# Reordering the copies and products around the first pairs of images in a fused attention and MLP block on eight cores

## The chip, the cores and the metric

The kernel runs on the 8 cores of one Trainium2 chip, 4 on each of its two dies. Every core has 16 of the 128 images and all parameters, and no core talks to another. The metric is the device time of the slowest core, in microseconds (us).

## The reference

For x of shape (128, 512, 14, 14), with 4 heads of 128 channels:

```
out   = batchnorm(x, bn1)
qkv   = dsconv(out, w_qkv_dw, w_qkv_pw)      # depthwise 3x3, then 512 -> 1536 pointwise
q, k, v = split(qkv); k, v = bilinear_to_7(k), bilinear_to_7(v)     # 14x14 -> 7x7
attn  = softmax((q @ k.T + bias) * SCALE)    # 196 x 49 for each image and head
o     = dsconv(attn @ v, w_out_dw, w_out_pw) + x
return relu(batchnorm(o, bn2)) @ w_mlp + o
```

All is float32.

## The kernel before

**Blocks and pairs.** A core's 16 images go through the first depthwise convolution in five blocks: blocks 0 and 1 of two images, blocks 2 to 4 of four. Channels lie on the partitions as four tiles t of 128. Attention works on pairs of images p = 0 to 7: block 0 is pair 0, block 1 pair 1, block 2 pairs 2 and 3, and so on. The second convolution and the output products come after it for four images at a time.

**First convolution of a block n.** `norm(n, t)` (ScalarE) writes the normalised x, `first_tap1(n, t)` (ScalarE) the first of nine taps into a PSUM accumulator, and `conv(1, n, u)` (VectorE) adds the other eight taps for the two tiles of half u, tap by tap and tile by tile in turn; the last tap writes `y_stage`. `take_y(n, t)` (ScalarE, line 667) copies y from there for the scores. `bilinear(n, t)` (GpSimd, lines 938, 941 and 949) waits for that copy in a block of four images, then makes the 7x7 grid `yb` in three instructions.

**Keys to scores.** `keys(n, k)` (TensorE, line 402) multiplies `yb` by the key weights; for block 2 these are two tiles of 8 matmuls, of which the first takes tiles s = 0 to 3 of `yb` in order and waits for each. `values(p)` (line 417), `back(n, k)` (line 433, eight tiles in block 2) and `scores(p, i)` (line 450) follow. ScalarE copies each result out of PSUM: `take_k` (675), `take_v` (681), `take_a` (692). These products share two banks of `mm_ps`, and a product waits until the one two before it has been copied. `high_yb(p)` (ScalarE) and `low_yb(p)` (GpSimd) split `yb` in a high and a low part for the values.

**Attention.** After the softmax, `turn(p, hp)` (TensorE, 463) transposes the probabilities of two heads, `take_pt(p, hp)` (ScalarE, 703) copies them out, `attend(p, hp)` (TensorE, 474) multiplies by the values into `att_ps`, and `take_pv(p, hp)` (ScalarE, 716, two instructions) copies that into `o_pad`. There is one `att_ps`, so `attend` waits for the `take_pv` of the one before it.

**Second convolution.** `first_tap2(m, t)` (ScalarE, 647) writes its first tap, `conv(2, m, u)` (VectorE, 840) adds eight more. `first_tap2(0, 0)` and `(0, 1)` need `take_pv` of heads pair 0 for pairs 0 and 1; both also need the accumulator of the same place in the convolution before, which is free when its last tap is done.

**Filling products.** `busy(k)` (TensorE, 363) multiplies an identity matrix by itself, 98x392, into the bank that comes next. Nothing reads it.

**Weights.** `high_weights(c)` (ScalarE, 753) and `low_weights(c)` (GpSimd, 990) split chunks of the value, output and MLP weights; `load_res` (SyncE) waits for all twelve low parts.

**Order.** No scheduler decides anything: each engine has its order written out as a list of such calls, and waits on semaphores in that order. The change rewrites parts of three of these lists. VectorE's and SyncE's lists stay. On VectorE, ahead of the place: `conv(1, 2, 1)`, then `conv(2, 0, 0)`, then `conv(2, 0, 1)` with `add_bias(2)` near its end.

Of the kernel before, what the change touches and what calls it, by code (L numbers as in the profile page):

```python
# [104 lines left out]
def build(nc, x, params, bias_in, w_q, w_k, w_v, w_out, w_mlp, out):  # L105
    with ExitStack() as ctx:
# [228 lines left out]
        def _(pe):  # L335
# [130 lines left out]
            def attend(p, hp):  # L466

                wait_taken(pe, "V", p, 0)
                wait_taken(pe, "PT", p, hp)
                open_pair("PV", p, hp)  # L470
                for h in range(2):
                    for i in range(2):
                        head = 2 * hp + h
                        last = nc.tensor.matmul(att_ps[:, i, HW * h:HW * (h + 1)],  # L474
                                                v_sb[JP * i:JP * i + J, p % 2, DH * head:DH * (head + 1)],
                                                pt_sb[JP * i:JP * i + J, head, :], start=True, stop=True)
                        if h:
                            last.then_inc(pv_ready, 1)
# [42 lines left out]
            mlp(0, 0); attend(3, 1); mlp(0, 1); attend(3, 0); mlp(0, 2); out_product(1, 3); mlp(0, 3)
            run(keys, 3, 0, 2); back(3, 0); run(mlp, 1, 0, 2); run(back, 3, 1, 3); mlp(1, 2); run(back, 3, 3, 8)
            run(scores, 4, 0, 2); mlp(1, 3); values(4); run(out_product, 2, 0, 3); scores(5, 0); turn(4, 0)
            out_product(2, 3); turn(4, 1); scores(5, 1); out_product(3, 0); attend(4, 1); values(5)
            run(out_product, 3, 1, 4); attend(4, 0); turn(5, 0); mlp(2, 0); attend(5, 0); turn(5, 1)
            run(mlp, 2, 1, 3); attend(5, 1); mlp(2, 3); run(keys, 4, 0, 2); run(back, 4, 0, 3); run(mlp, 3, 0, 3)
            run(back, 4, 3, 8); run(scores, 6, 0, 2); values(6); run(scores, 7, 0, 2); run(turn, 6, 0, 2); values(7)
            out_product(4, 0); attend(6, 1); out_product(4, 1); attend(6, 0); turn(7, 0); mlp(3, 3); turn(7, 1)
            attend(7, 0); run(out_product, 4, 2, 4); out_product(5, 0); attend(7, 1); run(out_product, 5, 1, 4)
            run(mlp, 4); run(out_product, 6); run(mlp, 5); run(out_product, 7, 0, 3); run(mlp, 6); out_product(7, 3)  # L530
            busy(28); busy(29); busy(30); run(mlp, 7)


        @block.sync
# [67 lines left out]
        def _(act):  # L602
# [167 lines left out]
            run(first_tap1, 2, 0, 2); high_weights(5); high_weights(6); take_k(1, 0); take_y(1, 2); high_weights(7)  # L770
            run(take_a, 1, 0, 2); exp(0); take_a(1, 2); take_y(1, 3); take_a(1, 3); high_weights(8); take_pt(0, 0)
            run(norm, 2, 2, 4); run(first_tap1, 2, 2, 4); take_pt(0, 1); take_v(0); high_yb(1); take_y(2, 0); exp(1)
            take_pv(0, 0); take_y(2, 1); take_v(1); take_pv(0, 1); take_pt(1, 0); take_pv(1, 0)
            run(first_tap2, 0, 0, 2); take_y(2, 2); take_pt(1, 1); high_weights(9); take_y(2, 3); high_yb(2)
            take_k(2, 0); take_pv(1, 1); norm(3, 0); take_k(2, 1); high_weights(10); run(first_tap2, 0, 2, 4)
            take_v(2); run(take_a, 2, 0, 8); high_yb(3); high2(0, 0); high_weights(11); norm(3, 1); high2(0, 1)
            run(first_tap1, 3, 0, 2); high2(0, 2); take_v(3); high2(0, 3); exp(2); run(take_out, 0, 0, 2)
            take_pt(2, 0); relu(0, 0); take_pt(2, 1); highh(0, 0); take_out(0, 2); take_pv(2, 1); relu(0, 1)
            highh(0, 1); exp(3); take_out(0, 3); run(norm, 3, 2, 4); run(first_tap1, 3, 2, 4); take_out(1, 0)
# [140 lines left out]
        def _(pool):  # L920
# [186 lines left out]
```

## Time and profile before

| | |
|---|---|
| median of 3 runs | 337.61 us (337.56 to 337.72) |
| the profiled execution | 338.36 us |
| its spans, first to last instruction | 332.5 to 336.6 us over the cores; core 3 the longest |
| busy on core 3 | TensorE 316.0, VectorE 273.4, ScalarE 193.8, GpSimd 228.4 us |
| chain that ended last on core 3 | TensorE 58%, VectorE 18%, GpSimd 11%, ScalarE 5%, issue 5% |

Times inside the profile count from a core's first instruction. PE is TensorE, PEld its weight loads, DVE VectorE, ACT ScalarE, POOL GpSimd. The clock is the granted clock of TensorE as a share of 2.4 GHz. Each float32 matmul shows as two records. A row's idle in square brackets is the idle time just ahead of its first instruction and what ended it. Starts of successive instructions on one engine lie a little closer than durations, since they overlap by some 0.1 us.

### The profile page before, as it was taken

How to read it: one execution, taken by the hardware profiler on the slowest of the kernel's cores; microseconds unless marked ns; L12 is line 12 of the kernel's file. 1: busy time of each engine (PE TensorE's matmuls, PEld its weight loads, DVE VectorE, ACT ScalarE, POOL GpSimd, SP SyncE). 2: the span in 40 equal slices, each digit the busy share in tenths (PEclk: the TensorE clock that was granted, in tenths of full speed). 3: DMA queues.
4: the chain of work that ended last, by engine and by line, in shares of the span. 5: the costliest groups of instructions: out<-in, count | busy, mean ns of one | idle time of the engine just before them, and what ended most of it. 6: DMA issues, size and time to landing. Idle time of an engine off the chain costs nothing.

```text
span 336.6 us, 4947 instructions; the slowest of 8 cores (332.5 to 336.6 us)
## 1 busy us (share of the span) xinstructions
PE 316.0 (94%) x1730; PEld 277.1 (82%) x1730; DVE 273.4 (81%) x354; ACT 193.8 (58%) x345; POOL 228.4 (68%) x218
## 2 busy tenths in 40 slices
PE   5999989976999998979999999999999999999996
PEld 2559977534989897868899988989988999999976
DVE  4999979999699998999999999899951399980212
ACT  4477375651675379567664676766244766756230
POOL 6488717898316748999435979856479286988450
PEclk9999999998799999999999999999999999999999
DMA  7996100330103500041830200000330112423322
GB/s 175 226 308 202 53 20 1 79 54 27 48 0 74 142 3 1 0 121 48 215 120 0 74 24 2 2 0 24 104 113 26 48 43 59 132 58 95 97 72 95
DMA packets 17464, 25.14 MB, mean 75 GB/s; under 512 B 5694, under 2 KB 14112, under 8 KB 17184
## 3 DMA queue, kind: packets, MB, share of 16 engines
q1 hardware_dynamic: 17440, 24.82, 26.8%
q8 instruction: 14, 0.23, 0.3%
q14 instruction: 10, 0.08, 0.1%
HBM read 18.40 MB, written 6.42 MB: 74 GB/s over the span
## 4 chain that ended last, share of the span: by engine, by line
PE 58%; DVE 18%; POOL 11%; ACT 5%; issue 5%; DMA 1%; POOLq 0%; SPq 0%; ACTq 0%; DVEq 0%
PE mm_ps L486 21%; DVE conv_ps L840 15%; PE att_ps L450 9%; PE mm_ps L402 7%; PE mm_ps L433 7%; PE mm_ps L417 4%; PE mm_ps L386 4%; PE mm_ps L363 3%; DVE y_stage L840 2%; POOL y_stage L938 2%; PE att_ps L474 2%; POOL h_lo L979 1%; POOL res L974 1%; POOL o_lo L955 1%; DMA res<-x 1%
## 5 line engine op out<-in xcount | busy, mean ns | idle before, releaser
L840 DVE SCALAR_TENSOR_TENSOR conv_ps<-o_pad,par,conv_ps 128x784 f32<-128x784 f32 (+1 forms) x140 | 110.1, 869 | 14.7 <-ACT conv_ps L647 14.2
L840 DVE SCALAR_TENSOR_TENSOR conv_ps<-x_pad,par,conv_ps 128x784 f32<-128x784 f32 x84 | 80.5, 1026 | 1.5 <-ACT conv_ps L639 1.5
L486 PE MATMUL mm_ps<-h_hi,wm_hi 128*128 128x392 f32 x128 | 45.4, 354 | 2.2 <-ACT z_sb L747 1.2
L486 PE MATMUL mm_ps<-o_hi,wo_hi 128*128 128x392 f32 x128 | 44.9, 351 | 0.6 <-POOL o_lo L955 0.3
L450 PE MATMUL att_ps<-a_sb,y_sb 128*98 128x196 f32 x256 | 44.4, 330 | 0.9 <-ACT a_sb L692 0.9
L974 POOL TENSOR_TENSOR res<-z_sb,res 128x392 f32<-128x392 f32 x32 | 32.7, 1026 | 17.3 <-ACT z_sb L728 12.9
L486 PE MATMUL mm_ps<-h_hi,wm_lo 128*128 128x392 f32 x128 | 43.7, 341 | 0.0
L486 PE MATMUL mm_ps<-o_lo,wo_hi 128*128 128x392 f32 x128 | 43.6, 341 | 0.0
L486 PE MATMUL mm_ps<-o_hi,wo_lo 128*128 128x392 f32 x128 | 43.6, 340 | 0.0
L486 PE MATMUL mm_ps<-h_lo,wm_hi 128*128 128x392 f32 x128 | 43.6, 340 | 0.0
L450 PEld LDWEIGHTS att_ps<-a_sb,y_sb 128*98 128x98 f32 x256 | 41.8, 165 | 2.1 <-ACT a_sb L692 1.6
L955 POOL TENSOR_TENSOR o_lo<-y_stage,o_hi 128x784 fp32r<-128x784 f32 (+1 forms) x20 | 28.5, 1429 | 15.9 <-ACT o_hi L656 15.9
L979 POOL TENSOR_TENSOR h_lo<-z_sb,h_hi 128x392 fp32r<-128x392 f32 x32 | 32.5, 1026 | 4.7 <-ACT h_hi L742 4.7
L938 POOL TENSOR_TENSOR y_stage<-y_stage,par 128x784 f32<-128x784 f32 (+1 forms) x18 | 26.3, 1463 | 7.9 <-DVE y_stage L840 5.4
L402 PE MATMUL mm_ps<-yb,wk 128*128 128x196 f32 (+1 forms) x160 | 27.7, 333 | 4.1 <-POOL yb L949 4.1
L402 PEld LDWEIGHTS mm_ps<-yb,wk 128*128 128x128 f32 x160 | 26.4, 208 | 6.1 <-POOL yb L949 5.2
L363 PE MATMUL mm_ps<-ident 128*98 128x392 f32 x62 | 25.9, 549 | 4.2 <-POOL ident L1002 4.0
L733 ACT ACTIVATE z_sb<-res,bn_shift,bn_scale 128x392 f32<-128x392 f32 x32 | 22.5, 707 | 11.4 <-POOL res L974 11.3
L433 PE MATMUL mm_ps<-k_sb,wq 128*128 128x196 f32 (+1 forms) x160 | 27.0, 314 | 1.5 <-issue 1.3
L433 PEld LDWEIGHTS mm_ps<-k_sb,wq 128*128 128x128 f32 x160 | 22.8, 190 | 6.3 <-issue 3.8
L486 PEld LDWEIGHTS mm_ps<-h_hi,wm_hi 128*128 128x128 f32 x128 | 24.0, 188 | 4.0 <-ACT z_sb L747 1.9
L879 DVE TENSOR_TENSOR res<-mm_ps,res 128x392 f32<-128x392 f32 x8 | 4.5, 567 | 27.6 <-PE mm_ps L486 27.6
(83 smaller groups left out, 628.1 us busy)
## 6 DMA issues: line engine op xcount, KB each, us to landing
res<-x SPq DMA_DIRECT2D x32, 196.0 KB, 3.6
out<-res SPq DMA_DIRECT2D x32, 196.0 KB, 2.1
x_in<-x SPq DMA_DIRECT2D x12, 392.0 KB, 5.2
x_in<-x SPq DMA_DIRECT2D x8, 196.0 KB, 4.9
wk<-w_k SPq DMA_DIRECT2D x1, 1024.0 KB, 8.5
res<-w_v SPq DMA_DIRECT2D x4, 256.0 KB, 7.1
res<-w_out SPq DMA_DIRECT2D x4, 256.0 KB, 5.7
wq<-w_q SPq DMA_DIRECT2D x1, 1024.0 KB, 8.7
```

The costliest lines, as they stand in the source:

```text
L363: nc.tensor.matmul(mm_ps[0:HALF, m % 2, 0:4 * HALF], ident[:, :], often, start=True, stop=True)
L386: last = nc.tensor.matmul(to[:, 0:images * HW], diagonals(t)[:, P * step:P * (step + 1)], inner(x_tile(n, t), images, dy, dx, 0, H), start ...
L402: last = nc.tensor.matmul(to[:, h * images * J:(h + 1) * images * J], wk[:, s, heads * k + h, :], yb[:, s, img % G:img % G + images, 0:J], ...
L433: last = nc.tensor.matmul(to[:, images * J * h:images * J * (h + 1)], wq[:, heads * half + h, s, :], k_sb[:, heads * half + h, at:at + ima ...
L450: last = nc.tensor.matmul(att_ps[0:HALF, i, HW * half:HW * (half + 1)], y_columns(n, s)[:, at:at + HALF], a_sb[:, s, (2 * p + i) % G, :], ...
L486: last = nc.tensor.matmul(to[:, 0:PAIR], w[name][:, at:at + P], r(s), start=(s == 0 and m == 0), stop=(s == T - 1 and m == 2))
L733: nc.scalar.activation(z_sb[:, u % 2, t, :], res[:, u % 2, t, :], ACT.Relu, bias=bn_shift[:, T + t:T + t + 1], scale=bn_scale[:, T + t:T + ...
L840: nc.vector.scalar_tensor_tensor(out=dst, in0=inner(pad, images, dy, dx, r0, rows), scalar=taps[:, 9 * t + step:9 * t + step + 1], in1=acc ...
L938: nc.gpsimd.tensor_tensor(by_row(bil, images), y, weights, ALU.mult).then_inc(bil_step, 1)
L955: nc.gpsimd.tensor_tensor(o_columns(o_lo, m, t), pixels(y_stage[:, t % 2, 0:G * rows * W], G), o_columns(o_hi, m, t).bitcast(F32), ALU.sub ...
L974: nc.gpsimd.tensor_tensor(res[:, u % 2, t, :], z_sb[:, u % 2, t, :], res[:, u % 2, t, :], ALU.add).then_inc(r_done, 1)
L979: nc.gpsimd.tensor_tensor(h_lo[:, t, :], z_sb[:, u % 2, t, :], h_hi[:, t, :].bitcast(F32), ALU.subtract).then_inc(loh_done, 1)
```

## The change

TensorE: both `attend` of pair 1 come right behind the two turned products, with one `busy` between them, and eleven `busy` behind them ahead of the keys of block 2. There were seven in that stretch, so five more in all. ScalarE: `take_pt(1, 1)` moves up beside `take_pt(1, 0)`; `take_y(2, 2)` moves ahead of `first_tap2(0, 0)`; `take_pv(1, 1)` and `norm(3, 0)` move up; `high_weights(10)` and `first_tap2(0, 2)` move behind the second `take_k`, the latter also behind `take_v(2)`, with `take_a(2, 0)` between it and `first_tap2(0, 3)`. GpSimd: `low_weights(7)` moves behind `low_yb(2)`.

```diff
@@ TensorE
-            run(turn, 1, 0, 2); busy(21); busy(22); attend(1, 0); busy(23); busy(24); busy(25); attend(1, 1); busy(26)
-            busy(27); run(keys, 2, 0, 2); values(2); run(back, 2, 0, 8); run(scores, 2, 0, 2); values(3)
+            run(turn, 1, 0, 2); attend(1, 0); busy(21); attend(1, 1); busy(22); busy(23); busy(24); busy(25); busy(26)
+            busy(27); busy(28); busy(29); busy(30); busy(31); busy(32); run(keys, 2, 0, 2); values(2)
...
@@ ScalarE
-            take_pv(0, 0); take_y(2, 1); take_v(1); take_pv(0, 1); take_pt(1, 0); take_pv(1, 0)
-            run(first_tap2, 0, 0, 2); take_y(2, 2); take_pt(1, 1); high_weights(9); take_y(2, 3); high_yb(2)
-            take_k(2, 0); take_pv(1, 1); norm(3, 0); take_k(2, 1); high_weights(10); run(first_tap2, 0, 2, 4)
-            take_v(2); run(take_a, 2, 0, 8); high_yb(3); high2(0, 0); high_weights(11); norm(3, 1); high2(0, 1)
+            take_pv(0, 0); take_y(2, 1); take_v(1); take_pv(0, 1); run(take_pt, 1, 0, 2); take_pv(1, 0); take_y(2, 2)
+            run(first_tap2, 0, 0, 2); take_pv(1, 1); take_y(2, 3); high_weights(9); norm(3, 0); high_yb(2)
+            run(take_k, 2, 0, 2); high_weights(10); take_v(2); first_tap2(0, 2); take_a(2, 0); first_tap2(0, 3)
+            run(take_a, 2, 1, 8); high_yb(3); high2(0, 0); high_weights(11); norm(3, 1); high2(0, 1)
@@ GpSimd
-            low_weights(7); run(bilinear, 2, 2, 4); low_yb(2); low_weights(8); low_weights(9); low_weights(10)
+            run(bilinear, 2, 2, 4); low_yb(2); low_weights(7); low_weights(8); low_weights(9); low_weights(10)
```

On TensorE, the stretch from the turned probabilities of pair 1 (line 463) to the values of pair 2 (line 417), as a difference:

```order
 L463 MATMUL mm_ps<-ident,s_sb 128x98 x8
-L363 MATMUL mm_ps<-ident 98x392 x2
-L474 MATMUL att_ps<-pt_sb,v_sb 128x196 x4
-L363 MATMUL mm_ps<-ident 98x392 x3
-L474 MATMUL att_ps<-pt_sb,v_sb 128x196 x4
-L363 MATMUL mm_ps<-ident 98x392 x2
+L474 MATMUL att_ps<-pt_sb,v_sb 128x196 x4
+L363 MATMUL mm_ps<-ident 98x392
+L474 MATMUL att_ps<-pt_sb,v_sb 128x196 x4
+L363 MATMUL mm_ps<-ident 98x392 x11
 L402 MATMUL mm_ps<-yb,wk 128x196 x16
```

The two attention products now stand with one filling product between them, and the fill stands in one piece ahead of the keys.

On ScalarE, before, from the first turned copy of pair 1 to the last copy of y of block 2:

```order
L703 ACTIVATE pt_sb<-mm_ps 128x392
L716 ACTIVATE o_pad<-att_ps 128x2x14x14 x2
L647 ACTIVATE conv_ps<-o_pad,par 128x784 x2
L667 ACTIVATE y_sb<-y_stage 128x784
L703 ACTIVATE pt_sb<-mm_ps 128x392
L753 ACTIVATE wm_hi<-res 128x512
L667 ACTIVATE y_sb<-y_stage 128x784
```

And in the change:

```order
L703 ACTIVATE pt_sb<-mm_ps 128x392 x2
L716 ACTIVATE o_pad<-att_ps 128x2x14x14 x2
L667 ACTIVATE y_sb<-y_stage 128x784
L647 ACTIVATE conv_ps<-o_pad,par 128x784 x2
L716 ACTIVATE o_pad<-att_ps 128x2x14x14 x2
L667 ACTIVATE y_sb<-y_stage 128x784
```

The second turned copy is up, and one copy of y stands ahead of the two first taps.

On ScalarE a little further on, before, from the second copy of the keys of block 2:

```order
L675 ACTIVATE k_sb<-mm_ps 128x392
L753 ACTIVATE wm_hi<-res 128x512
L647 ACTIVATE conv_ps<-o_pad,par 128x784 x2
L681 ACTIVATE v_sb<-mm_ps 113x512
L692 ACTIVATE a_sb<-mm_ps 128x2x4x49 x8
```

And in the change:

```order
L675 ACTIVATE k_sb<-mm_ps 128x392 x2
L753 ACTIVATE wm_hi<-res 128x512
L681 ACTIVATE v_sb<-mm_ps 113x512
L647 ACTIVATE conv_ps<-o_pad,par 128x784
L692 ACTIVATE a_sb<-mm_ps 128x2x4x49
L647 ACTIVATE conv_ps<-o_pad,par 128x784
L692 ACTIVATE a_sb<-mm_ps 128x2x4x49 x7
```

The first taps of tiles 2 and 3 now stand behind the copy of the values, and a copy of the `back` products stands between them.

## Rows read from the trace of the kernel before

**Rows 1.** Spans and mean granted clock by core, three of the eight.

```profile
core 1: 332.9 us, clock 0.993
...
core 3: 336.6 us, clock 0.990
...
core 7: 333.0 us, clock 1.000
```

**Rows 2.** Timeline of VectorE: core 3 three rows, then core 7.

```profile
73.10 13.28 DVE L840 SCALAR_TENSOR_TENSOR conv_ps<-o_pad,par,conv_ps 128x784 f32<-128x784 f32 x14
86.29 1.96 DVE L840 SCALAR_TENSOR_TENSOR y_stage<-o_pad,par,conv_ps 128x784 f32<-128x784 f32 x2
91.31 13.28 DVE L840 SCALAR_TENSOR_TENSOR conv_ps<-o_pad,par,conv_ps 128x784 f32<-128x784 f32 x14 [3.06 <-ACT conv_ps L647]
...
88.22 6.69 DVE L840 SCALAR_TENSOR_TENSOR conv_ps<-o_pad,par,conv_ps 128x784 f32<-128x784 f32 x7
```

**Rows 3.** Timeline of VectorE much later, core 3 then core 7.

```profile
301.40 0.62 DVE L840 SCALAR_TENSOR_TENSOR y_stage<-o_pad,par,conv_ps 128x392 f32<-128x392 f32 x1 [0.26 <-POOL o_lo L955]
313.57 0.56 DVE L879 TENSOR_TENSOR res<-mm_ps,res 128x392 f32<-128x392 f32 x1 [11.54 <-PE mm_ps L486]
...
298.35 0.62 DVE L840 SCALAR_TENSOR_TENSOR y_stage<-o_pad,par,conv_ps 128x392 f32<-128x392 f32 x1 [0.26 <-POOL o_lo L955]
309.94 0.57 DVE L879 TENSOR_TENSOR res<-mm_ps,res 128x392 f32<-128x392 f32 x1 [10.97 <-PE mm_ps L486]
```

**Rows 4.** Timeline of ScalarE, core 3: start, duration, line, tiles, idle ahead.

```profile
71.12 0.93 ACT L716 ACTIVATE o_pad<-att_ps 128x392 f32<-128x392 f32 x2 [2.51 <-PE att_ps L474]
72.14 1.85 ACT L647 ACTIVATE conv_ps<-o_pad,par 128x784 f32<-128x784 f32 x2
73.93 0.84 ACT L667 ACTIVATE y_sb<-y_stage 128x784 f32<-128x784 f32 x1
74.68 0.48 ACT L703 ACTIVATE pt_sb<-mm_ps 128x392 f32<-128x392 f32 x1
...
81.88 0.53 ACT L761 ACTIVATE yb_hi<-yb 128x392 fp32r<-128x392 f32 x1 [5.46 <-POOL yb L949]
...
90.36 1.75 ACT L647 ACTIVATE conv_ps<-o_pad,par 128x784 f32<-128x784 f32 x2
92.22 0.60 ACT L681 ACTIVATE v_sb<-mm_ps 113x512 f32<-113x512 f32 x1
92.89 0.50 ACT L692 ACTIVATE a_sb<-mm_ps 128x392 f32<-128x392 f32 x1
```

**Rows 5.** Timeline of TensorE, core 3 five rows, then core 7.

```profile
68.67 1.56 PE L363 MATMUL mm_ps<-ident 128*98 128x392 f32 x4 [0.25 <-ACT pt_sb L703]
70.16 0.93 PE L474 MATMUL att_ps<-pt_sb,v_sb 49*128 49x196 f32 x8
...
75.25 0.93 PE L474 MATMUL att_ps<-pt_sb,v_sb 49*128 49x196 f32 x8 [2.01 <-ACT pt_sb L703]
...
77.52 1.38 PE L402 MATMUL mm_ps<-yb,wk 128*128 128x196 f32 x6
81.84 7.57 PE L402 MATMUL mm_ps<-yb,wk 128*128 128x196 f32 x26 [2.95 <-POOL yb L949]
...
81.75 4.58 PE L402 MATMUL mm_ps<-yb,wk 128*128 128x196 f32 x26 [2.95 <-POOL yb L949]
```

**Rows 6.** Busy time in windows: core 3, then core 1 (columns PE, PEld, DVE, ACT, POOL).

```profile
81.50:88.00 6.50, 6.16 (x19) 6.17 (x20) 6.50 (x8) 2.79 (x5) 3.74 (x4) 0.50 0.00 0
...
74.00:78.00 4.00, 2.84 (x11) 1.64 (x12) 4.00 (x6) 2.33 (x4) 3.27 (x4) 0.73 0.47 119
```

**Rows 7.** Timeline of GpSimd, core 3.

```profile
70.50 3.79 POOL L990 TENSOR_TENSOR wo_lo<-res,wo_hi 128x512 fp32r<-128x512 f32 x3
74.85 1.71 POOL L938 TENSOR_TENSOR y_stage<-y_stage,par 128x784 f32<-128x784 f32 x1 [0.56 <-ACT y_sb L667]
...
78.41 1.70 POOL L938 TENSOR_TENSOR y_stage<-y_stage,par 128x784 f32<-128x784 f32 x1 [0.17 <-POOL yb L949]
```

More of the change, by code:

```diff
@@ L516, in _ @@
             busy(15); attend(0, 0); busy(16); busy(17); values(1); attend(0, 1); busy(18); busy(19); busy(20)
-            run(turn, 1, 0, 2); busy(21); busy(22); attend(1, 0); busy(23); busy(24); busy(25); attend(1, 1); busy(26)
-            busy(27); run(keys, 2, 0, 2); values(2); run(back, 2, 0, 8); run(scores, 2, 0, 2); values(3)
-            run(scores, 3, 0, 2); run(out_product, 0, 0, 2); run(turn, 2, 0, 2); out_product(0, 2); attend(2, 1)
-            out_product(0, 3); run(out_product, 1, 0, 2); attend(2, 0); run(turn, 3, 0, 2); out_product(1, 2)
@@ L521, in _ @@
[L521 to L530, printed above, removed]
@@ L531, in _ @@
-            busy(28); busy(29); busy(30); run(mlp, 7)
+            run(turn, 1, 0, 2); attend(1, 0); busy(21); attend(1, 1); busy(22); busy(23); busy(24); busy(25); busy(26)
+            busy(27); busy(28); busy(29); busy(30); busy(31); busy(32); run(keys, 2, 0, 2); values(2)
+            run(back, 2, 0, 8); run(scores, 2, 0, 2); values(3); run(scores, 3, 0, 2); run(out_product, 0, 0, 2)
+            run(turn, 2, 0, 2); out_product(0, 2); attend(2, 1); out_product(0, 3); run(out_product, 1, 0, 2)
@@ new lines, in _ @@
+            attend(2, 0); run(turn, 3, 0, 2); out_product(1, 2); mlp(0, 0); attend(3, 1); mlp(0, 1); attend(3, 0)
+            mlp(0, 2); out_product(1, 3); mlp(0, 3); run(keys, 3, 0, 2); back(3, 0); run(mlp, 1, 0, 2)
+            run(back, 3, 1, 3); mlp(1, 2); run(back, 3, 3, 8); run(scores, 4, 0, 2); mlp(1, 3); values(4)
+            run(out_product, 2, 0, 3); scores(5, 0); turn(4, 0); out_product(2, 3); turn(4, 1); scores(5, 1)
+            out_product(3, 0); attend(4, 1); values(5); run(out_product, 3, 1, 4); attend(4, 0); turn(5, 0); mlp(2, 0)
@@ new lines, in _ @@
+            attend(5, 0); turn(5, 1); run(mlp, 2, 1, 3); attend(5, 1); mlp(2, 3); run(keys, 4, 0, 2)
+            run(back, 4, 0, 3); run(mlp, 3, 0, 3); run(back, 4, 3, 8); run(scores, 6, 0, 2); values(6)
+            run(scores, 7, 0, 2); run(turn, 6, 0, 2); values(7); out_product(4, 0); attend(6, 1); out_product(4, 1)
+            attend(6, 0); turn(7, 0); mlp(3, 3); turn(7, 1); attend(7, 0); run(out_product, 4, 2, 4)
+            out_product(5, 0); attend(7, 1); run(out_product, 5, 1, 4); run(mlp, 4); run(out_product, 6); run(mlp, 5)
@@ L534, in _ @@
+            run(out_product, 7, 0, 3); run(mlp, 6); out_product(7, 3); busy(33); busy(34); busy(35); run(mlp, 7)
         @block.sync
```

## Prediction

> **What bounds the kernel now.** I first compared the cores, since the time is that of the slowest. They do the same work, yet core 3 takes 336.6 us and core 7 333.0 us, and core 3's mean clock is lower [rows 1]. By the same view cores 0, 2 and 6 go with core 3 (335.9 to 336.1 us), cores 1, 4 and 5 with core 7 (332.5 to 333.8). So one program shows two courses, and the question is where they part.
>
> The timeline of VectorE answers it. On core 3 `conv(2, 0, 0)` runs from 73.10 us, its last two taps at 86.29 end at 88.25, and then VectorE is idle for 3.06 us until `first_tap2(0, 2)` is there; `conv(2, 0, 1)` starts at 91.31. On core 7 it starts at 88.22, with no wait [rows 2]. The difference is 3.09 us. At VectorE's last convolution step it is 301.40 against 298.35, still 3.05 us; at its first addition of the MLP it is 3.63, as core 3 waited 11.54 us there against 10.97 [rows 3], and 3.6 is what the spans differ by. So a shift of the start of `conv(2, 0, 1)` goes through to the end one for one, through 210 us of VectorE, GpSimd and TensorE work. That is the conversion that I use for the whole sum. The other 0.57 us came late and has nothing to do with this place.
>
> Why the wait? ScalarE did `first_tap2(0, 2)` at 90.36 [rows 4], behind the second `take_k`, so behind the keys. These resumed at 81.84 when `bilinear(2, 3)` was done, and took 7.57 us on core 3 and 4.58 us on core 7 for the same 26 records [rows 5]: in 81.5 to 88 us core 3's TensorE had a clock of 0.50, that is 1.2 GHz instead of 2.4 [rows 6]. Ahead of the fall TensorE was idle twice, 2.01 us before the second `attend(1, 1)` (it waited for `take_pt(1, 1)`, which stood behind two first taps and a copy of y) and 2.95 us inside the keys, waiting for the grid [rows 5].
>
> **The change, part by part** (core 3's times).
>
> TensorE's fill. `take_pt(1, 0)` ends where TensorE's wait ended, at 68.67 [rows 5], so `attend(1, 0)` starts there instead of at 70.16. Its copy came 0.96 us after its start (71.12 against 70.16) and takes 0.93 [rows 4], so it runs 69.63 to 70.56; `take_pt(1, 1)` fits ahead of it. `attend(1, 1)` starts at about 70.6 instead of 75.25 and ends by 71.5. Eleven fills at 1.56 / 2, less the overlap, 0.66 to 0.75 us each, last 7.3 to 8.2 us: to 78.8 to 79.7. Then three matmuls of the keys, 1.38 us less their overlap [rows 5], to between 79.8 and 80.9.
>
> The grid. Three chunks of low weights took 3.79 us from 70.50, so two end at 73.0. `bilinear(2, 2)` waited until `take_y(2, 2)` was done and began at 74.85 [rows 7]. That copy was at 73.93 behind the two first taps [rows 4]; the last tap it needs is done when the first tap could start, at 72.14, so it now starts there and is done at 72.98. `bilinear(2, 2)` begins at 73.05, 1.80 us earlier. The step to the next is 78.41 - 74.85 = 3.56 us and from there to the keys 81.84 - 78.41 = 3.43 us, so the keys resume at 80.05. The third chunk, 1.26 us, goes behind `low_yb(2)` and is hidden: the next of its results that anyone waits for, all twelve chunks, hangs on the last chunk, which ScalarE releases only behind `take_a(2, 7)`. Without that cover it would cost its 1.26 us. `take_y(2, 3)` must be done by 76.6: first taps at 72.9 to 74.7 (1.79 from start to start of what follows), two copies of `take_pv(1, 1)` 0.8, then 0.84, makes 76.3. It holds, by 0.3 us.
>
> So TensorE's idle ahead of the keys is 0 to 0.3 us instead of 2.95, and that ahead of the second attention product 0.3 to 0.4 instead of 2.01. I take it that the clock stays at 1.00, as on core 7, where even both idle times did not bring it down. The keys then take 4.58.
>
> The first taps. `take_y(2, 2)` ahead of `first_tap2(0, 0)` costs what it occupies ScalarE, from 73.93 to 74.68 = 0.75 us [rows 4]. VectorE stands right behind (73.10), with nothing to cover this: `conv(2, 0, 0)` starts at 73.85 and ends at 89.00. This is a true loss of 0.75 us on the bounding chain of every core.
>
> `first_tap2(0, 2)` needs the last tap of tile 0, at 86.29 + 0.75 + 0.98 = 88.02, and now also that `take_v(2)` is through. On core 3 `take_v(2)` came 92.22 - 81.84 = 10.38 us after the keys resumed [rows 4, 5], of which 2.99 are the slow clock; 7.39 are left: 87.4, and ScalarE is free at 88.0. Both conditions meet at 88.1, the tap is there at 89.0, and VectorE starts at about 89.07. That is 2.24 us earlier than 91.31.
>
> `first_tap2(0, 3)` now stands behind `take_a(2, 0)`. The gap from `take_v(2)` to that copy was 0.67 us, so the product is ready by 88.2; ScalarE copies from 88.95 to 89.4 and starts the tap then, done at 90.3. VectorE would want it 0.94 us after its start, at 90.0, and gets it at 90.35. Price 0.34 us. Bounds: nothing, if the two overlap better, or 0.5 us, a whole copy [rows 4].
>
> `norm(3, 0)` and `high_weights(9)` go into ScalarE's idle 5.46 us ahead of `high_yb(2)` at 81.88 [rows 4]: nothing. Without that cover `norm` would cost its 1 us on the keys' copies. It releases SyncE's next load of x some 10 us earlier, into a stretch where core 3's DMA share is 0.00 [rows 6]. Behind ScalarE's moved first taps, `take_a(2, 1)` is 0.9 us later relative to its product, and TensorE waits for banks twice for about 0.5 us; it still begins `scores(2)` about 95, and `add_bias(2)` on VectorE comes after 14 taps, at 102.3, so this is hidden by 2 us.
>
> **Sum.** -3.06 for the stall, + 0.75 for the copy of y ahead (together -2.31, where the handover leaves -2.24), + 0.34 for the copy between: **-1.90 us**. Against the profiled execution: span 336.6 to 334.7, time 338.36 to 336.5. The median of the runs is 0.75 us below the profiled one, as the late 0.57 us of core 3 need not be in them; I carry the difference over: 337.61 - 1.90 = **335.7 us**. Cores that were not slow before, such as core 7, should get slower, by 0.75 + 0.34 = 1.1 us at most, to some 334.0: all cores end near each other.
>
> **A rule against it.** Core 1 had its clock down too, but in 74 to 78 us (0.73) [rows 6] and back in time, at no cost in span [rows 1]; core 7 never. The same idle times gave three courses. The Trainium skill (TensorE: Matmul & The Clock Gate, part 1, "What's actually happening") says that the window in which activity is watched is free-running, so a run's phase decides where the clock changes. This case's trace agrees, with 1.000, 0.993 and 0.990. By that rule a shorter idle time lowers the odds of a fall but one can still come at an unlucky place; by the rows I take the fall as gone.
>
> **The rivals.**
>
> (a) The clock falls at the keys all the same, on one core or more. For it: TensorE still has short waits, and the slowest core counts. Against: the long ones are filled. Then the keys take 7.57 from 80.05 and `take_v(2)` comes at 90.4, 10.38 later; the first tap of tile 2, which before did not have to wait for it, starts at 90.95 instead of 90.36, and tile 3's is there at 93.2, where VectorE before wanted it at 92.25. That is + 0.95 us: **338.6**, slower. It decides when the keys lose more than 1.9 us, so with the clock down for about two thirds of the 2.99 us that it can cost. Chance 0.11.
>
> (b) The clock falls for a part of the keys, or the fill overruns the grid and the first taps meet a late `take_v`. Up to 1.9 us of the gain go: **336.9 to 337.6**. Chance 0.07.
>
> (c) Neither the copy between the taps nor the late 0.57 us shows: -2.24 - 0.57, **334.9 to 335.2**. Chance 0.08.
>
> (d) The stall is hidden anyway. Against it: the 3.05 us that were still there at 301 us [rows 3]. It is part of (b).
>
> **How the numbers follow.** The forecast has a chance of 0.74, with 335.2 to 336.3 as its own range: 0.75 us of the copy and the handover are known within 0.2, the copy between the taps within 0 to 0.5, and cores of the slow group differ by 0.2. The range for 8 in 10 leaves out (a) and most of (b): 334.9 to 336.9. A measurement of this kernel can tell about 0.2%, 0.7 us. Faster by more than that: the forecast and (c), 0.82. Within it: (b), 0.07. Slower: (a), 0.11.
>
> **What would show it.** Mean clocks of 1.00 on all cores, or nearly; spans within 1 us of each other; keys of block 2 as 26 records in 4.6 us from about 80; VectorE at about 73.85 and 89.1 with no wait above 0.4 us; a small wait at the second step of `conv(2, 0, 1)`. I am wrong if a core shows 0.50 after 80 us, if VectorE waits for `first_tap2(0, 2)`, or if the 2 us are there at 91 but not at 300.

## The result, and the profile after

| | before | after |
|---|---|---|
| median of six runs | 337.78 us | 336.55 us |
| lowest of them | 337.56 us | 336.42 us |
| ratio, 95% interval | | 0.9962, 0.995 to 0.9975 |

The change makes the kernel faster by 0.38% or 1.28 us by the ratio, about two thirds of the 1.90 us forecast. (One run of before, at 370.66 us, is left out of the ratio.) The profiled execution of the change took 336.66 us with a span of 334.9 us on core 1. By cores (span and mean granted clock):

```profile
core 0: 333.4 us, clock 1.000
core 1: 334.9 us, clock 0.995
core 2: 333.4 us, clock 1.000
core 3: 333.9 us, clock 1.000
core 4: 334.8 us, clock 0.994
core 5: 333.9 us, clock 1.000
core 6: 333.9 us, clock 0.999
core 7: 334.7 us, clock 0.994
```

Before, the cores stood between 332.5 and 336.6 us; now they are within 1.5 us. The 336 us group is gone [rows 1], but cores 1, 4 and 7 still have a mean clock below 1.

VectorE's timeline on core 1, first around the place of the stall, then late (start, duration, line, tiles, idle ahead), against [rows 2] and [rows 3]:

```profile
71.27 1.97 DVE L840 SCALAR_TENSOR_TENSOR y_stage<-x_pad,par,conv_ps 128x784 f32<-128x784 f32 x2
74.03 13.28 DVE L840 SCALAR_TENSOR_TENSOR conv_ps<-o_pad,par,conv_ps 128x784 f32<-128x784 f32 x14 [0.80 <-ACT conv_ps L647]
87.22 1.97 DVE L840 SCALAR_TENSOR_TENSOR y_stage<-o_pad,par,conv_ps 128x784 f32<-128x784 f32 x2
89.24 1.04 DVE L840 SCALAR_TENSOR_TENSOR conv_ps<-o_pad,par,conv_ps 128x784 f32<-128x784 f32 x1
90.46 2.92 DVE L840 SCALAR_TENSOR_TENSOR conv_ps<-o_pad,par,conv_ps 128x784 f32<-128x784 f32 x3 [0.18 <-ACT conv_ps L647]
...
300.28 0.62 DVE L840 SCALAR_TENSOR_TENSOR y_stage<-o_pad,par,conv_ps 128x392 f32<-128x392 f32 x1 [0.24 <-POOL o_lo L955]
311.88 0.57 DVE L879 TENSOR_TENSOR res<-mm_ps,res 128x392 f32<-128x392 f32 x1 [10.97 <-PE mm_ps L486]
```

The stall of 3.06 us is gone; in its place stand idle of 0.80 us ahead of `conv(2, 0, 0)` and of 0.18 us at the second step of `conv(2, 0, 1)`. (VectorE's instructions overlap: steps without a wait follow each other after (87.22 - 74.03) / 14 = 0.94 us though one lasts 1.04, so the second step, 1.22 us after the first, is 0.28 us late for its idle of 0.18.) Starts differ by core, so I measure from the last two taps on `x_pad` (71.27 here) to the start of `conv(2, 0, 1)`: 17.97 us. In the execution before it was 20.23 on core 3 (71.08 to 91.31) and 17.25 on core 7 (70.97 to 88.22).

TensorE's timeline, core 1, against [rows 5]:

```profile
70.89 0.94 PE L474 MATMUL att_ps<-pt_sb,v_sb 49*128 49x196 f32 x8 [0.23 <-ACT o_pad L716]
71.75 7.49 PE L363 MATMUL mm_ps<-ident 128*98 128x392 f32 x22
79.07 5.79 PE L402 MATMUL mm_ps<-yb,wk 128*128 128x196 f32 x32
```

The eleven fills run from 71.75 to the keys without a gap, and the 32 key records follow without one: no 2.01 and no 2.95 us idle. ScalarE, core 1, against [rows 4]:

```profile
72.33 0.87 ACT L667 ACTIVATE y_sb<-y_stage 128x784 f32<-128x784 f32 x1 [1.59 <-DVE y_stage L840]
73.09 1.74 ACT L647 ACTIVATE conv_ps<-o_pad,par 128x784 f32<-128x784 f32 x2
...
88.28 0.92 ACT L647 ACTIVATE conv_ps<-o_pad,par 128x784 f32<-128x784 f32 x1
89.14 0.48 ACT L692 ACTIVATE a_sb<-mm_ps 128x392 f32<-128x392 f32 x1
89.52 0.91 ACT L647 ACTIVATE conv_ps<-o_pad,par 128x784 f32<-128x784 f32 x1
```

The copy of y starts 0.76 us ahead of the first taps (72.33 to 73.09), and the copy of scores between the taps of tiles 2 and 3. GpSimd began `bilinear(2, 2)` at 73.27 and `bilinear(2, 3)` at 76.83, where [rows 7] had 74.85 and 78.41.

Busy time in windows, core 1 (columns PE, PEld, DVE, ACT, POOL, then granted clock, DMA share, GB/s), against [rows 6]:

```profile
81.50:88.00 6.50, 6.50 (x37) 5.83 (x35) 6.50 (x8) 1.83 (x4) 5.45 (x5) 1.00 0.00 0
128.00:132.00 4.00, 3.54 (x15) 3.43 (x14) 4.00 (x6) 3.73 (x9) 3.89 (x4) 0.57 0.00 0
```

The clock is 1.00 (2.4 GHz) at the keys, where core 3 had 0.50 (1.2 GHz). What core 1 still loses lies at 128 us; cores 0, 2, 3, 5 and 6 do not have it. The timeline of TensorE there, core 1:

```profile
128.60 0.89 PE L463 MATMUL mm_ps<-ident,s_sb 98*128 98x98 f32 x4 [0.46 <-ACT z_sb L728]
129.19 0.68 PE L486 MATMUL mm_ps<-o_hi,wo_hi 128*128 128x392 f32 x1
```

On core 3 of the same execution the same four records took 0.53 us and the matmul 0.43, behind idle of 0.87 and 0.46 us where core 1 had 0.89 and 0.46.

So two questions stay: which part of the change brings the gain, and why the slowest core fell less than the 1.90 us that the place itself gave.

### The profile page after: what moved, and what is told of

Read it like the earlier page. It is cut to its first block, busy times and chain, and to the rows that moved or that the text cites. A ratio compares the mean times of both kernels' runs of the same rounds, so it can differ in the third digit from the quotient of the medians.

```text
span 334.9 us, 4967 instructions; the slowest of 8 cores (333.4 to 334.9 us)
## 1 busy us (share of the span) xinstructions
PE 317.7 (95%) x1740; PEld 277.3 (83%) x1740; DVE 273.7 (82%) x354; ACT 194.0 (58%) x345; POOL 228.4 (68%) x218
## 4 chain that ended last, share of the span: by engine, by line
PE 60%; DVE 23%; POOL 6%; issue 5%; ACT 4%; DMA 1%; POOLq 0%; ACTq 0%; DVEq 0%
PE mm_ps L486 33%; DVE conv_ps L840 20%; PE att_ps L450 9%; PE mm_ps L433 5%; PE mm_ps L402 5%; PE mm_ps L417 3%; POOL y_stage L938 2%; PE att_ps L474 2%; POOL y_stage L941 1%; DVE y_stage L840 1%; DMA par<-params 1%; PE mm_ps L463 1%; ACT conv_ps L639 1%; POOL yb L949 1%; PE mm_ps L363 1%
## 5 line engine op out<-in xcount | busy, mean ns | idle before, releaser
L363 PE MATMUL mm_ps<-ident 128*98 128x392 f32 x72 | 28.8, 537 | 4.0 <-POOL ident L1002 4.0
L486 PEld LDWEIGHTS mm_ps<-o_hi,wo_hi 128*128 128x128 f32 x128 | 24.5, 191 | 2.5 <-issue 1.4
L402 PEld LDWEIGHTS mm_ps<-yb,wk 128*128 128x128 f32 x160 | 23.5, 191 | 3.2 <-POOL yb L949 2.3
```

What stands on the lines that cost most here:

```text
L402: last = nc.tensor.matmul(to[:, h * images * J:(h + 1) * images * J], wk[:, s, heads * k + h, :], yb[:, s, img % G:img % G + images, 0:J], ...
L486: last = nc.tensor.matmul(to[:, 0:PAIR], w[name][:, at:at + P], r(s), start=(s == 0 and m == 0), stop=(s == T - 1 and m == 2))
```

## The experiments

They ran on three chips, each group beside runs of the kernel before on the same chip; ratios are against those. In the code cuts "..." marks what is left out. My theory: the fill alone ends the stall, and the moves on ScalarE cost 0.75 + 0.2 us. Its rivals: the moves are what ends the stall; or, for the shortfall, the clock fall at 128 us now sets the slowest core.

### First group: one part each

On this chip the kernel before took some 344.6 us, and the clock was held down in dense stretches on every core (see the last section). Runs differ by 1 to 2 us, so the ratios decide nothing; the stretch of 70 to 92 us has clock 1.00 where nothing fell, and there the traces can be read.

**The fill alone**: before's orders on ScalarE and GpSimd, and eight more fills on TensorE.

```diff
-run(turn, 1, 0, 2); busy(21); busy(22); attend(1, 0); busy(23); busy(24); busy(25); attend(1, 1); busy(26)
-busy(27); run(keys, 2, 0, 2); ...
+run(turn, 1, 0, 2); busy(21); busy(22); attend(1, 0); busy(23); ... busy(28); attend(1, 1); busy(29)
+busy(30); ... busy(35); run(keys, 2, 0, 2); ...
```

> The kernel before with eight more filling products and nothing else: three more ahead of attend(1, 1), five more ahead of the keys of block 2. Theory (the gain is the clock at the keys): no core is at 0.50 while the keys of block 2 run, they take 4.6 us everywhere, VectorE starts conv(2, 0, 1) at about 88.2 us without a wait as core 7 did before, and the spans come to 333.0 to 333.8, so the time to 334.7 to 335.4, below the change itself. Rival (the earlier grid and the earlier attention copies are what pays): the clock alone gives less than 1 us, 336.9 or more.

Measured: ratio 0.9977 (0.9953 to 1.0001). Timeline of VectorE, core 0:

```profile
72.74 1.97 DVE L840 SCALAR_TENSOR_TENSOR y_stage<-x_pad,par,conv_ps 128x784 f32<-128x784 f32 x2
74.75 13.28 DVE L840 SCALAR_TENSOR_TENSOR conv_ps<-o_pad,par,conv_ps 128x784 f32<-128x784 f32 x14
...
90.01 7.63 DVE L840 SCALAR_TENSOR_TENSOR conv_ps<-o_pad,par,conv_ps 128x784 f32<-128x784 f32 x8
```

No wait at all: 17.27 us from the first row to the last, and the clock 1.00 in 80 to 88 us, on all eight cores. In the trace the fill alone ends the stall, without the change's two waits. Whether the time falls as expected could not be told on this chip.

**The moves alone**: the change's ScalarE and GpSimd, before's TensorE.

```diff
-take_pv(0, 0); take_y(2, 1); take_v(1); take_pv(0, 1); take_pt(1, 0); take_pv(1, 0)
-run(first_tap2, 0, 0, 2); take_y(2, 2); take_pt(1, 1); high_weights(9); take_y(2, 3); high_yb(2)
+take_pv(0, 0); take_y(2, 1); take_v(1); take_pv(0, 1); run(take_pt, 1, 0, 2); take_pv(1, 0); take_y(2, 2)
+run(first_tap2, 0, 0, 2); take_pv(1, 1); take_y(2, 3); high_weights(9); norm(3, 0); high_yb(2)
...
```

> The change's lists on ScalarE and GpSimd with TensorE's list of before, so with seven filling products spread as before and nothing ahead of the keys. Theory (the clock): TensorE is idle for some 3 us ahead of the last grid tile, the clock falls on some cores while the keys run, take_v(2) is late and the first taps behind it with it, so VectorE starts conv(2, 0, 1) near 92 us there, and the time is 337.8 to 338.7, no better than before. Rival (the grid 1.8 us earlier pays by itself): 336.0 to 336.6, like the change.

Measured: ratio 1.0003 (0.9981 to 1.0025). TensorE's keys, core 0, and the busy time in a window (columns as above):

```profile
81.25 7.29 PE L402 MATMUL mm_ps<-yb,wk 128*128 128x196 f32 x26 [2.96 <-POOL yb L949]
...
80.00:84.00 4.00, 2.75 (x8) 2.75 (x9) 4.00 (x5) 0.53 (x1) 3.22 (x4) 0.50 0.25 93
```

and VectorE, core 0:

```profile
75.00 13.28 DVE L840 SCALAR_TENSOR_TENSOR conv_ps<-o_pad,par,conv_ps 128x784 f32<-128x784 f32 x14 [0.80 <-ACT conv_ps L647]
...
92.80 1.04 DVE L840 SCALAR_TENSOR_TENSOR conv_ps<-o_pad,par,conv_ps 128x784 f32<-128x784 f32 x1 [2.64 <-ACT conv_ps L647]
94.02 3.86 DVE L840 SCALAR_TENSOR_TENSOR conv_ps<-o_pad,par,conv_ps 128x784 f32<-128x784 f32 x4 [0.18 <-ACT conv_ps L647]
```

The idle time ahead of the keys stays, only earlier; the clock falls (0.50 in 80 to 84 us on core 0, 0.50 to 0.73 over the eight cores), and both costs of the moves are paid besides. VectorE waits at the start of `conv(2, 0, 1)` on every core. The moves do not end the stall.

**One first tap ahead of the copy of y**, both later taps ahead of `take_v(2)`, twelve fills:

```diff
-...; run(take_pt, 1, 0, 2); take_pv(1, 0); take_y(2, 2)
-run(first_tap2, 0, 0, 2); take_pv(1, 1); ...
-...; high_weights(10); take_v(2); first_tap2(0, 2); take_a(2, 0); first_tap2(0, 3)
-run(take_a, 2, 1, 8); ...
+...; run(take_pt, 1, 0, 2); take_pv(1, 0); first_tap2(0, 0)
+take_y(2, 2); first_tap2(0, 1); take_pv(1, 1); ...
+...; high_weights(10); run(first_tap2, 0, 2, 4); take_v(2)
+run(take_a, 2, 0, 8); ...
```

> The change with VectorE's way kept free: first_tap2(0, 0) ahead of take_y(2, 2) again, first_tap2(0, 2) and (0, 3) ahead of take_v(2), one more filling product as the grid is 0.9 us later. Theory (the copy of y ahead of the first tap costs 0.79 us on the bounding chain, the copy between the taps 0.18): VectorE starts conv(2, 0, 0) 0.8 us earlier than in the change and has no wait up to conv(2, 0, 1); 0.9 us less than the change, 335.6. Rival (what the later grid and the later take_v cost takes it back): scores(2) is late for add_bias(2), and the time is that of the change, 336.5.

Measured: 0.9979 (0.9957 to 1.0002). I had expected the copy between two taps to be covered. It isn't, as VectorE on core 0 shows:

```profile
74.63 1.04 DVE L840 SCALAR_TENSOR_TENSOR conv_ps<-o_pad,par,conv_ps 128x784 f32<-128x784 f32 x1
76.21 12.34 DVE L840 SCALAR_TENSOR_TENSOR conv_ps<-o_pad,par,conv_ps 128x784 f32<-128x784 f32 x13 [0.54 <-ACT conv_ps L647]
```

The wait moved from the first step to the second, 0.54 instead of 0.80 us: VectorE needs the second tap one step (about 1 us) after the first, and ScalarE's tap and copy together take longer. The stretch took 17.85 us (72.62 to 90.47).

**Both later taps ahead of `take_v(2)`**, else the change. That is where the kernel before had them, behind the second `take_k` and `high_weights(10)`; those two keep their order in the change, and only the taps move.

```diff
-...; take_v(2); first_tap2(0, 2); take_a(2, 0); first_tap2(0, 3)
-run(take_a, 2, 1, 8); ...
+...; run(first_tap2, 0, 2, 4); take_v(2)
+run(take_a, 2, 0, 8); ...
```

> The change with first_tap2(0, 2) and (0, 3) ahead of take_v(2) and no copy between them, all else as in the change. Theory: only the wait of 0.18 us at the second step of conv(2, 0, 1) goes, 0.2 us less than the change, 336.3, while take_v(2) comes 1.2 us later and is hidden by the 2 us that scores(2) has. Rival (the late take_v is not hidden): add_bias(2) waits for scores(2), and the time is 0.5 us or more above the change.

Measured: 1.0009 (0.9988 to 1.003), which says nothing on 0.2 us. In the trace of core 0 the second step of `conv(2, 0, 1)` has no wait, and the first comes 17.96 us after the mark (the last two taps on `x_pad`): the order behind `take_v(2)` costs that wait and no more.

### Second group: the fill taken back, all taps ahead

The chip of this group had before at 338.2 us. There the kernel before was profiled once more and the change was run again, both unedited.

> The kernel before once more, for a profile on the same chip as the other runs of this call. Theory: cores part again by where TensorE's clock falls near the keys of block 2; those at 0.50 during the keys have VectorE waiting 3 us for first_tap2(0, 2), the others not.

Measured: spans from 332.6 to 336.2 us. Five cores are in the 335.4 to 336.2 group and three in the 332.6 to 333.2 group, but other ones than in [rows 1]: core 3 is among the short ones here, and cores 1, 4 and 7 among the long ones. Which core stalls isn't the core's own trait. Nor is the stall always whole: on cores 4 and 7 the clock was back for a part of the keys (0.90 and 0.84 in 84 to 88 us), and VectorE started `conv(2, 0, 1)` 18.63 and 18.92 us after the mark, not 20.2.

> The change once more, beside the others. Theory: no core at 0.50 while the keys of block 2 run, VectorE 0.8 us late at conv(2, 0, 0) and 0.2 us more at its second step; on a chip whose clock is not held down otherwise 1.2 us less than before. Where the clock falls elsewhere for other reasons, the difference drowns: within 0.3% of before.

Measured: 337.26 us, ratio 0.9963 (0.9946 to 0.998), the first result once more. Spans 333.9 to 335.3; five of the eight cores had the fall at 128 us.

**The change with five fills fewer**, six instead of eleven ahead of the keys:

```diff
-busy(27); busy(28); busy(29); busy(30); busy(31); busy(32); run(keys, 2, 0, 2); values(2)
+busy(27); run(keys, 2, 0, 2); values(2)
```

> The change with five filling products fewer ahead of the keys, so as many as before. Theory: TensorE is idle for 3 us or more ahead of the last grid tile, the clock is at 0.50 for the keys on some cores, and since the first taps stand behind take_v(2), those cores lose 2.9 us against the change and end above before: 338.3 to 338.7 on a chip where before takes 337.7. Rival (the clock is not what counts, the earlier grid and the copies are): the time of the change.

Measured: 338.48 us, ratio 1.0005 (0.9987 to 1.0023). TensorE on core 3, and a window:

```profile
80.00 6.26 PE L402 MATMUL mm_ps<-yb,wk 128*128 128x196 f32 x26 [2.95 <-POOL yb L949]
...
80.00:84.00 4.00, 4.00 (x14) 4.00 (x15) 4.00 (x5) 1.03 (x2) 3.35 (x3) 0.57 0.12 48
```

and VectorE:

```profile
90.54 1.04 DVE L840 SCALAR_TENSOR_TENSOR conv_ps<-o_pad,par,conv_ps 128x784 f32<-128x784 f32 x1 [1.61 <-ACT conv_ps L647]
```

With the grid just as early as in the change (keys resume at 80.00), but TensorE idle for 2.95 us ahead, the clock is 0.57 in 80 to 84 us and the stall is back. All of the gain is gone. So the fill does it, not the earlier grid. The other cores say the same: all eight of this profile have 0.57 to 0.69 in 80 to 84 us and a wait at the start of `conv(2, 0, 1)`, while none of the change's 16 in its two profiles and none of the fill alone's 16 has a clock below 1.00 in 80 to 88 us or that wait. In the two profiles of the kernel before 9 of 16 have both.

**All four first taps ahead of the copies**: the change's TensorE with three more fills (14 ahead of the keys), and on ScalarE

```diff
-...; take_pv(1, 0); take_y(2, 2)
-run(first_tap2, 0, 0, 2); take_pv(1, 1); ...
-...; take_v(2); first_tap2(0, 2); take_a(2, 0); first_tap2(0, 3)
-run(take_a, 2, 1, 8); ...
+...; take_pv(1, 0)
+run(first_tap2, 0, 0, 2); take_y(2, 2); take_pv(1, 1); ...
+...; run(first_tap2, 0, 2, 4); take_v(2)
+run(take_a, 2, 0, 8); ...
```

> The change with all four first taps of the second convolution ahead of the copies, as before: (0, 0) and (0, 1) ahead of take_y(2, 2), (0, 2) and (0, 3) ahead of take_v(2); fourteen filling products ahead of the keys, as the grid is 1.8 us later. Theory: the copy of y and the copy between the taps cost 0.97 us on VectorE's way, so this is 0.9 us less than the change: VectorE from its last tap of block 2 to conv(2, 0, 1) takes 17.25 us as on core 7 before, not 18.0 and a wait. Rival (the early grid of the change is worth as much): same time as the change.

Measured: 335.69 us, ratio 0.9915 (0.9892 to 0.9939), from four runs. VectorE on core 6:

```profile
70.99 1.96 DVE L840 SCALAR_TENSOR_TENSOR y_stage<-x_pad,par,conv_ps 128x784 f32<-128x784 f32 x2
73.00 13.28 DVE L840 SCALAR_TENSOR_TENSOR conv_ps<-o_pad,par,conv_ps 128x784 f32<-128x784 f32 x14
...
88.27 6.69 DVE L840 SCALAR_TENSOR_TENSOR conv_ps<-o_pad,par,conv_ps 128x784 f32<-128x784 f32 x7
```

17.28 us without a wait, as with the fill alone, and faster than the change.

### Third group: where the rest of the gain is

The chip of this group had before at 337.74 us.

**The fill alone again**, the same kernel on a chip without the low clock.

> The kernel before with eight more filling products and nothing else, again, hoped for on a chip whose clock is at 1.00 elsewhere. Theory (the clock at the keys is the whole gain): spans of 333.0 to 334.2, 2 us and more below before, ratio 0.992 to 0.994, and 0.9 us below the change. Rival (the earlier copies and grid carry part): ratio 0.996 or more.

Measured: 335.91 us, ratio 0.995 (0.9937 to 0.9963), between the theory's 0.992 to 0.994 and the rival's 0.996. TensorE on core 3 (its VectorE starts `conv(2, 0, 1)` at 88.29, without a wait):

```profile
76.06 4.85 PE L363 MATMUL mm_ps<-ident 128*98 128x392 f32 x14
80.75 5.64 PE L402 MATMUL mm_ps<-yb,wk 128*128 128x196 f32 x32
```

**Only the copy of y behind**: the change with `take_y(2, 2)` behind the first taps and 14 fills; the later taps stay behind `take_v(2)`.

```diff
-take_pv(0, 0); take_y(2, 1); take_v(1); take_pv(0, 1); run(take_pt, 1, 0, 2); take_pv(1, 0); take_y(2, 2)
-run(first_tap2, 0, 0, 2); take_pv(1, 1); ...
+take_pv(0, 0); take_y(2, 1); take_v(1); take_pv(0, 1); run(take_pt, 1, 0, 2); take_pv(1, 0)
+run(first_tap2, 0, 0, 2); take_y(2, 2); take_pv(1, 1); ...
```

> The change with one move undone, take_y(2, 2) behind both first taps again, and fourteen filling products as the grid is 1.8 us later; first_tap2(0, 2) and (0, 3) stay behind take_v(2). Theory: VectorE starts conv(2, 0, 0) 0.8 us earlier, but the keys and so take_v(2) are 1.8 us later, at 89.2, and VectorE waits for first_tap2(0, 2) until 90.8 instead of starting at 89.1: 1.7 us more than the change at its first step, so 338.0 where before is 337.8. So the copy of y ahead is the price of having the taps behind take_v(2). Rival: the 0.8 us are won, 335.7.

Measured: 338.27 us, ratio 1.0017 (1.0007 to 1.0028). Timeline of ScalarE, core 0:

```profile
89.02 0.60 ACT L681 ACTIVATE v_sb<-mm_ps 113x512 f32<-113x512 f32 x1 [1.76 <-PE mm_ps L417]
89.51 0.91 ACT L647 ACTIVATE conv_ps<-o_pad,par 128x784 f32<-128x784 f32 x1
```

`conv(2, 0, 0)` began on time at 72.84, but the grid and the keys come 1.5 us later than on core 1 of the change (80.53 against 79.07; 1.9 by the mark), so `take_v(2)` ends at 89.6, and the first tap behind it makes VectorE wait 2.46 us (90.46), at full clock. So the change's two moves on ScalarE only make sense together: taps behind `take_v(2)` need the early grid, and the early grid costs 0.74 us. With the taps ahead of `take_v(2)` neither is needed. It also shows that the stall needs no clock fall: whatever makes the release of the first taps late costs the same.

**The change with a fill at 128 us**: one ahead of each of two output products.

```diff
-run(turn, 2, 0, 2); out_product(0, 2); attend(2, 1); out_product(0, 3); run(out_product, 1, 0, 2)
+run(turn, 2, 0, 2); out_product(0, 2); attend(2, 1); out_product(0, 3); busy(33); out_product(1, 0); busy(34); out_product(1, 1)
```

> The change with two more filling products, one ahead of out_product(1, 0) and one ahead of out_product(1, 1), where TensorE otherwise waits 0.87 and 0.46 us at turn(3, 0) and turn(3, 1) for ScalarE. Theory (the rest of the missing gain is the clock's fall at 128 us on some cores): no or few cores at 0.994, the slowest core 0.6 us below the change's, 336.0 on a chip where before is 337.8, ratio 0.994. Rival (the fall there has to do with other waits, or the slowest core is set by something else): as many cores at 0.994 and the change's time.

Measured: 336.73 us, ratio 0.9972 (0.9962 to 0.9982). The fall at 128 us is gone: none of 64 records of a core has a mean clock of 0.996 or less, where the change had 37 of 80 on the second chip. But the time isn't lower. VectorE on core 6, the slowest, at clock 0.999:

```profile
71.31 1.96 DVE L840 SCALAR_TENSOR_TENSOR y_stage<-x_pad,par,conv_ps 128x784 f32<-128x784 f32 x2
...
311.81 0.57 DVE L879 TENSOR_TENSOR res<-mm_ps,res 128x392 f32<-128x392 f32 x1 [11.45 <-PE mm_ps L486]
```

and on core 4, the fastest:

```profile
70.51 1.97 DVE L840 SCALAR_TENSOR_TENSOR y_stage<-x_pad,par,conv_ps 128x784 f32<-128x784 f32 x2
...
310.51 0.57 DVE L879 TENSOR_TENSOR res<-mm_ps,res 128x392 f32<-128x392 f32 x1 [10.97 <-PE mm_ps L486]
```

Of the 1.3 us between them (334.8 and 333.5), 0.80 are there at 71 us, ahead of everything that the change touches, and 0.48 come from the last product, 11.45 against 10.97. The theory that the late fall makes the shortfall falls with this. It costs the core that has it about 0.7 to 1.0 us (means of the change's cores with and without it: 334.63 and 333.95, on the second chip 334.99 and 334.02), but without it another core is last at nearly the same time. Two limits: the plain change was not run on this chip, and the two fills may cost something themselves, as the mean core of this kernel ends at 334.15.

**All taps ahead and both late fills**: the kernel with all taps ahead, and

```diff
-attend(2, 1); out_product(0, 3); run(out_product, 1, 0, 2)
+attend(2, 1); out_product(0, 3); busy(36); out_product(1, 0); busy(37); out_product(1, 1)
```

> The kernel with all four first taps ahead of the copies and fourteen filling products ahead of the keys, with the same two filling products ahead of out_product(1, 0) and (1, 1). Theory: the best of all, 0.9 us below the change with the late fill, ratio 0.991, all cores at 1.00. Rival: as the kernel without the two, 0.9915, or slower, if the two push out_product(1, *) onto ScalarE's way.

Measured: 335.79 us, ratio 0.9939 (0.9926 to 0.9952). All eight cores lie between 332.8 and 333.5 us, with clocks of 0.999 or 1.000. Against the fill alone on the same chip (335.91) the two late fills bring nothing that can be told, and the expected ratio of 0.991 was not reached. But against the change with the late fills (336.73, also this chip) it is 0.94 us, for 0.9 expected: the two kernels differ only in the two copies and three fills, so this is what the change's two waits cost.

## Why the prediction was right, and where it missed

**The cause and the direction were right.** The stall of 3.06 us came from keys at 1.2 GHz, and those from TensorE's idle time ahead. The three traces that differ in TensorE's list alone show it: the change (clock 1.00, no stall), five fills fewer (0.57, a stall of 1.61), the moves alone (0.50, a stall of 2.64). The time, 336.55, lies within the range of 334.9 to 336.9, but outside the 335.2 to 336.3 that the forecast had as its own, and short of rival (b)'s 336.9: the range held for a reason that no rival named. Two signs failed with it: the spans lie within 1.5 us, not 1, and cores 1, 4 and 7 had a clock fall after 80 us, though not at the keys. Rival (a), a fall at the keys all the same, did not happen in the change, but it is what the kernel with five fills fewer shows, and its price was too high: by the ratio 0.2 us above before, for 0.95 in the sum. On core 3 the keys took 6.26 us there, not 7.57.

**The stretch itself.** From the mark to the second step of `conv(2, 0, 1)` core 3 before and core 1 after differ by 20.23 - 17.97 = 2.26, less 0.28: -1.98 us, for a forecast of -1.90. It held at the end of the span too on the cores that had stalled: their mean was 335.9 us before on the second chip and 334.0 with the change, where the later fall did not come (stalled: the records with a span over 335 us, some of them with the later fall too). By steps:

| step | forecast | measured, core 1 |
|---|---|---|
| second `attend(1, 1)` starts | 70.6 | 70.89 |
| fill ends, keys start | 78.8 to 79.7 | 79.07 |
| `bilinear(2, 2)` earlier by | 1.80 | 1.58, by the mark 1.77 |
| clock at the keys | 1.00 | 1.00 |
| copy of y ahead | +0.75 | +0.74 |
| copy between the taps | +0.34 | +0.28 |
| `conv(2, 0, 1)` starts | 89.07 | 89.24 |
| span, unstalled core | +1.1 at most | about +0.8 |

The mark itself is at 71.27 here against 71.08. The +0.74 is the step from the mark to `conv(2, 0, 0)`: 2.76 us here (74.03 - 71.27), 2.02 on core 3 of the fill alone in the third group (73.03 - 71.01). The last row is from the second chip: the unstalled records of before have a mean of 333.2 us, the change's without the late fall 334.0. The copy between the taps cost less than forecast since ScalarE began the second tap 0.38 us after the start of the copy, where I had taken 0.45; its instructions too follow each other sooner than they last.

**The step that missed** is the last of the sum: "I carry the difference over: 337.61 - 1.90", with "all cores end near each other". I took what one stalled core gains as what the slowest of eight gains. The time is 1.67 to 1.82 us over the slowest span in every run, so the spans tell it. On the second chip the slowest span fell from 336.4 to 335.5 us (medians over the runs), by 0.9, and on the first from about 336.0 to 334.8, by 1.2; a stalled core gained 1.9. Before, about half of the cores stalled (51 of 96 records of a core on the second chip, 50 of 128 on the third), and the slowest stood 0.3 to 0.5 us above the mean of the stalled ones. Now all eight compete for the last place, and the slowest stands 0.7 to 0.9 above the mean of its like: 334.8 to 333.95 for the change in the first comparison (the mean over cores without the late fall), 335.0 to 334.15 with the fills at 128 us, 334.2 to 333.3 for the fill alone, 334.0 to 333.3 and 334.1 to 333.2 for the two kernels with all taps ahead. The difference, some 0.4 to 0.5 us, is most of the 0.62 us between -1.90 and -1.28. This is a count over records; no experiment takes the spread away. (Between 336.55 and the forecast time of 335.7 there is also 0.17 us of the base, 337.78 in this comparison for 337.61.)

What makes the spread? Two parts are shown: a lead of some cores that is there ahead of the place, up to 0.80 us at 71 us, and some 0.5 us in the last product, which I had seen in [rows 3] as the late 0.57 us of core 3 and took for something that "need not be" in the other runs. The fall at 128 us is a third, where it comes. The kernel before had it too: in its second profile cores 4 and 7 have a clock of 0.65 and 0.71 in 128 to 132 us. The lead grows in steps: in the run with the late fills VectorE's first convolution step is 0.24 us later on core 6 than on core 4 (7.64 against 7.40), another is 0.43 later (34.41 against 33.98), and from 48 us on it is 0.80. The first step goes with the first wait for the parameters' transfer, 0.63 us against 0.35; the others are open, and no kernel was made that changes any of them. Which core gets the longer last product is open too.

**The change's own cost** came as forecast, and I did not draw the conclusion: if +0.75 and +0.34 are losses of every core, a version without them should be better. It is, on each chip that had both: 335.69 us with all taps ahead against 337.26 for the change on the second, 335.79 against 336.73 with the late fills in both on the third. The ratios are 0.9915 and 0.9939 with all taps ahead, and 0.995 with the fill alone, so eight fills and no other move do better than the change, or at least as well (0.9937 to 0.9963 against 0.995 to 0.9975 overlap; on one chip the change was only run with the late fills, 0.9972).

## What to carry to other kernels

When a matmul engine's idle time brings its clock down just ahead of work that others wait for, first fill it with dummy matmuls, alone, and look at the copies only then: here eight fills gave all of the gain, and the copies that were moved with them gave a part of it back. A gain that half of the cores can have is worth less at the slowest core than on those, because the rest of the spread shows below it; read how far the slowest core stands from the mean of its like, and add that. And of two moves that need each other (taps behind `take_v`, copy of y ahead) try both undone, not one: one undone alone was slower than the kernel before.

## What the runs showed of the hardware

The first group's chip gave a third clock. Busy time in windows on core 0, the kernel with the fill alone:

```profile
80.00:88.00 8.00, 8.00 (x42) 6.50 (x41) 8.00 (x10) 2.79 (x5) 6.68 (x6) 1.00 0.00 0
92.00:100.00 8.00, 8.00 (x39) 7.19 (x39) 8.00 (x9) 5.24 (x11) 0.92 (x2) 0.81 0.00 0
100.00:120.00 20.00, 19.72 (x105) 18.52 (x104) 18.30 (x22) 9.34 (x15) 13.10 (x10) 0.87 0.36 91
```

With TensorE busy throughout, the granted clock was 0.81, and on all eight cores 0.81 or 0.82 in 92 to 96 us; mean clocks over the span were 0.958 to 0.967, and the kernel before took some 344.6 us. In 92 to 108 us the kernel with all taps ahead and the late fills had 1.00 on all cores of another chip. The Trainium skill (TensorE: Matmul & The Clock Gate, part 1, "Seeing it yourself") tells of a peak-current limit that takes a whole die to 13/16 of the clock under dense matmuls; 13/16 is 0.81, so that trace agrees in the level, and the other two chips do not show it.

The same idle time did not always have the same result, also at 128 us: idle of 0.87 and 0.46 us left core 3 at 1.00, and 0.89 and 0.46 left core 1 at 0.57.

Nor did it stay the same. In the first profile of the kernel before cores 1, 4 and 5 fell right behind the idle time of 2.0 us: their clock was 0.50 to 0.61 in 76 to 78 us and 1.00 again in 80 to 82. TensorE did the fill and the first keys slower meanwhile, so it was idle for only 1.49 to 1.70 us ahead of the rest of the keys, and the clock stayed up. Cores 0, 2, 3 and 6 still had 1.00 in 78 to 80 us and fell in the idle time of 2.95 us (0.71 to 0.78 in 80 to 82). Here the early fall was the cheap one: it came where nothing waited for TensorE.
